# Attention among a tile's rows, with transposed scores and the maximum carried as a row of the contraction

## The chip, the cores and the metric

One Trainium2 chip (trn2), one core. The time is the device time of one execution in microseconds (us), the median of the runs; a single execution under the hardware profiler gives the trace. TensorE (PE), VectorE (DVE), ScalarE (ACT), GpSimd (POOL) and SyncE (SP) each work through an order of their own and meet through semaphores.

## The reference, cut to what matters

The reference is twelve residual blocks on `x` of 16 sequences x 100 tokens x 256. Three of them hold a self-attention with 16 heads of 16:

```python
def _L1_attn_ref(x, ...):            # latent attention, causal
    k_eff = (W_dq.T @ W_uq.T @ W_uk).reshape(nh, hs, n_kvl)
    c_kv = x @ W_dkv.T
    q = (x @ W_dq.T @ W_uq.T).reshape(B, T, nh, hs)
    q_lat = jnp.einsum('bqhd,hdl->bhql', q, k_eff)
    attn = jnp.einsum('bhql,bkl->bhqk', q_lat, c_kv) / sqrt(hs)
    attn = softmax(where(causal, attn, -inf))
...
def _L2_ffn_ref(hidden_states, ...): # 16 query heads, 8 key and value heads
    scores = jnp.einsum('sbhd,tbhd->bhst', q, k) / sqrt(HEAD_DIM)
    attn = softmax(where(causal[None, None], scores, NEG))
    attn_out = jnp.einsum('bhst,tbhd->sbhd', attn, v).reshape(S, B, H)
...
def _L3_attn_ref(x, ...):            # no mask, a relative term of every key
    content = jnp.einsum('bhid,bhjd->bhij', q, k)
    rel = jnp.einsum('bhid,rd->bhir', q, rel_emb)
    scores = (content + pad(rel)) / sqrt(dh)
    out = jnp.einsum('bhij,bhjd->bhid', softmax(scores), v)
```

In the second one the sequences are the attended axis, so attention runs among the 16 sequences at each of the 100 tokens.

## The kernel before

The class `SelfAttention` (L1051 to L1177) does the attention of three stages: `latent_attention` (L1180, 16 items of 100 rows, a causal mask), `moe_transformer` (L2699, 13 items, tiles of 128 rows of eight tokens by 16 sequences, the last of 64, a mask that allows only rows of the same token) and `relative_attention` (L2458, 16 items of 100 rows, no mask). This document calls them the latent, the token-grouped and the relative stage. Every item takes two steps, one for each half of 8 heads; so the loops have 32, 26 and 32 steps, and some more at the end that empty the pipe.

Each stage first makes transposed queries and keys for all rows (chunks of 400 columns, `qT`, `kT` or `qkT`; 256 rows as two halves of 128), evacuated from PSUM by ACT and DVE in turn. Then the loop runs. Every engine has the loop written out in its own function (`tensor`, `scalar`, `vector`), and the order within a step is that of the code; nothing is reordered later. `Turns` hands out PSUM banks in a ring: `claim` makes PE wait until the bank's last reader has freed it, `full` and `emptied` are the semaphores on either side. Four single banks and two pairs (for scores) exist.

A step, before:

- `vector_keys` (L1136, DVE, once an item, two operations): keys times a head mask, so that one matmul of 128 contraction rows gives four heads' scores side by side.
- `tensor_scores` (L1086, PE): two such fp32 matmuls over 4 heads (400 or 512 columns), each followed in masked stages by a bf16 matmul of an identity with the mask (L1091). An fp32 matmul shows as two passes in the trace.
- `vector_max` (L1148, L1151, DVE): maximum of each head's row and its product with -0.25.
- `scalar_exp` (L1125, ACT): eight exponentials, one a head, with that bias and a running sum.
- `tensor_transposes` (L1101, PE): eight transposes of the probabilities of the step before, copied out by DVE (`vector_transposed`, L1157, L1163).
- `tensor_out` (L1113, PE): eight fp32 matmuls with the transposed probabilities as the stationary operand and 16 columns of values, for the step two before; DVE scales the result (`vector_out`, L1174).
- values (L380, `gemm`) once an item; the output's transposes and projection in the relative stage, its transposes (L2764) in the token-grouped one; and in the latent and relative stage the next block's norm (`k.nxt`), whose reciprocal root for groups of four items runs on POOL (L244).

PE's order in a step is: values (even steps), scores, the norm's transposes, output of step n-2, transposes of step n-1.

Of the kernel before, what the change touches and what calls it, by code (L numbers as in the profile page):

```python
# [1050 lines left out]
class SelfAttention:  # L1051
# [3 lines left out]
    def __init__(self, k, s, items, width_of, mask=None):  # L1055
        self.k, self.items, self.width_of, self.mask = k, items, width_of, mask
        n = self.n = width_of(0)
        self.head_mask, self.head_mask_loaded = s.plain("head_features")
        self.keys, self.probs = s.ring("keys_by_head", 2, [P, HEADS, n]), s.ring("probs", 3, [P, 8, n])
        self.small, self.pT = s.ring("softmax_small", 5, [P, 4, 8]), s.ring("probsT", 2, [P, 8, n])  # L1060
        self.out = s.ring("heads_out", 3, [P, D])
        self.keys_done, self.shift_done = s.flag("keys_by_head_done"), s.flag("neg_max_done")
        if mask is not None:
            self.table, self.table_loaded = s.plain(mask)
            self.mask_table, self.ident = s.sb("mask_bf16", [P, 4, n], BF16), s.sb("ident_bf16", [P, P], BF16)
            self.mask_set = s.flag("mask_set")
        self.one, self.two = Turns(k.singles), Turns(k.pairs)

    def steps(self):
        return range(2 * self.items + 4)  # L1070

    def vector_mask(self):
        k, dve, n = self.k, self.k.nc.vector, self.n
        dve.wait_ge(*self.table_loaded.at(1))
        dve.tensor_copy(self.mask_table[0:n], self.table[0:n, :].unsqueeze(1).broadcast_to([n, 4, n])
                        ).then_inc(self.mask_set.tick(), 1)
        dve.tensor_copy(self.ident[:], k.ident[:]).then_inc(self.mask_set.tick(), 1)

    def tensor_scores(self, step, qT, cols):
        pe, i, half = self.k.nc.tensor, step // 2, step % 2  # L1080
        n = self.width_of(i)
        bank = self.two.claim(pe, ("scores", step))
        pe.wait_ge(*self.keys_done.at(2 * i + half + 1))
        for q in range(2):
            h0, out = 8 * half + 4 * q, bank.t[0:n, q, 0:4 * n].rearrange("p (h s) -> p h s", h=4)
            ins = pe.matmul(out, qT[:, half, cols], self.keys[i % 2][:, h0:h0 + 4, 0:n], start=True,  # L1086
                            stop=self.mask is None)
            if self.mask is not None:
                if step == 0 and q == 0:
                    pe.wait_ge(*self.mask_set.at(2))  # L1090
                ins = pe.matmul(out, self.ident[0:n, 0:n], self.mask_table[0:n, :, 0:n], start=False, stop=True)  # L1091
        ins.then_inc(bank.full, 1)

    def tensor_transposes(self, step):
        pe, n = self.k.nc.tensor, self.width_of(step // 2)
        for q in range(2):
            bank = self.one.claim(pe, ("probsT", step, q))
            if q == 0:
                pe.wait_ge(*self.two.emptied(("scores", step)))
            for h in range(4):  # L1100
                ins = pe.transpose(bank.t[0:n, h * n:(h + 1) * n], self.probs[step % 3][0:n, 4 * q + h, 0:n],  # L1101
                                   self.k.ident[0:n, 0:n])
            ins.then_inc(bank.full, 1)

    def tensor_out(self, step, value_of):
        pe, i, half = self.k.nc.tensor, step // 2, step % 2
        n = self.width_of(i)
        bank = self.one.claim(pe, ("out", step))
        pe.wait_ge(*self.one.emptied(("probsT", step, 1)))
        if half == 0:  # L1110
            pe.wait_ge(*self.one.emptied(("values", i)))
        for h in range(8):
            ins = pe.matmul(bank.t[0:n, h * 16:(h + 1) * 16], self.pT[step % 2][0:n, h, 0:n],  # L1113
                            value_of(i, 8 * half + h), start=True, stop=True)
        ins.then_inc(bank.full, 1)

    def scalar_exp(self, step):
        act, n = self.k.nc.scalar, self.width_of(step // 2)
        sm, p = self.small[step % 5], self.probs[step % 3]
        S = self.two.tile(("scores", step))[0:n, :, 0:4 * n].rearrange("p q (h s) -> p q h s", h=4)  # L1120
        act.wait_ge(*self.shift_done.at(step + 1))
        if step >= 3:
            act.wait_ge(*self.one.full(("probsT", step - 3, 1)))
        for h in range(8):
            ins = act.activation(p[0:n, h, 0:n], S[:, h // 4, h % 4, :], ACT.Exp, bias=sm[0:n, 1, h:h + 1],  # L1125
                                 scale=0.25, accum_out=sm[0:n, 2, h:h + 1])
        ins.then_inc(self.two.free(("scores", step)), 1)

    def vector_keys(self, i, kT, cols):
        dve, n = self.k.nc.vector, self.width_of(i)  # L1130
        if i == 0:
            dve.wait_ge(*self.head_mask_loaded.at(1))
        if i >= 2:
            dve.wait_ge(*self.two.full(("scores", 2 * i - 3)))
        for c in range(DC):
            dve.tensor_tensor(self.keys[i % 2][:, 8 * c:8 * c + 8, 0:n],  # L1136
                              kT[:, c, cols].unsqueeze(1).broadcast_to([P, 8, n]),
                              self.head_mask[:].unsqueeze(2).broadcast_to([P, 8, n]),
                              ALU.mult).then_inc(self.keys_done.tick(), 1)

    def vector_max(self, step):
        k, dve, n = self.k, self.k.nc.vector, self.width_of(step // 2)
        sm = self.small[step % 5]
        S = self.two.tile(("scores", step))[0:n, :, 0:4 * n].rearrange("p q (h s) -> p q h s", h=4)
        dve.wait_ge(*self.two.full(("scores", step)))
        if step >= 5:
            dve.wait_ge(*self.one.emptied(("out", step - 5)))
        dve.tensor_reduce(sm[0:n, 0, :].rearrange("p (q h) -> p q h", q=2), S, AX.X, ALU.max  # L1148
                          ).then_inc(k.dve_step.tick(), 1)
        dve.wait_ge(*k.dve_step.now())  # L1150
        dve.tensor_scalar(sm[0:n, 1, :], sm[0:n, 0, :], -0.25, None, ALU.mult).then_inc(self.shift_done.tick(), 1)  # L1151

    def vector_transposed(self, step):
        k, dve, n = self.k, self.k.nc.vector, self.width_of(step // 2)
        sm, pT = self.small[step % 5], self.pT[step % 2]
        dve.wait_ge(*self.two.emptied(("scores", step)))
        dve.reciprocal(sm[0:n, 3, :], sm[0:n, 2, :]).then_inc(k.dve_step.tick(), 1)  # L1157
        if step >= 2:
            dve.wait_ge(*self.one.full(("out", step - 2)))
        for q in range(2):  # L1160
            key = ("probsT", step, q)
            dve.wait_ge(*self.one.full(key))
            dve.tensor_copy(pT[0:n, 4 * q:4 * q + 4, 0:n],  # L1163
                            self.one.tile(key)[0:n, 0:4 * n].rearrange("p (h s) -> p h s", h=4)
                            ).then_inc(self.one.free(key), 1)

    def vector_out(self, step, wait_out_used):
        dve, i, half = self.k.nc.vector, step // 2, step % 2
        n, sm, key = self.width_of(step // 2), self.small[step % 5], ("out", step)
        dve.wait_ge(*self.one.full(key))  # L1170
        dve.wait_ge(*self.one.emptied(("probsT", step, 1)))
        if half == 0 and i >= 3:
            wait_out_used(i - 3)
# [2024 lines left out]
```

## Time and profile before

| | |
|---|---|
| median of 3 runs | 4055.15 us (4053.99 to 4060.82) |
| the profiled execution | 4054.54 us, its span 4053.2 us |
| PE busy over the span | 3218.6 us, 79% |
| DVE, ACT, POOL busy | 2147.7, 1481.0, 648.0 us |
| mean granted clock of PE | 0.888 |
| the chain of work that ended last, by engine | PE 57%, issue 15%, DVE 13%, ACT 6%, POOL 5%, DMA 2% |
| of it L1086, L1113, L1101, L1136 | 3%, 3%, 1%, 1% |

Busy time is a sum over the whole span, the chain a walk back from the last instruction. The three loops that the change touches take some 500 us of the 4053. The granted clock is a share of PE's full 2.4 GHz; the records show two levels, 1.00 and 0.50, and a stretch's mean lies between them. In a timeline row the first number is the start, the second the time to the end of the last instruction in the row; consecutive starts give what a group occupies, since matmuls overlap at their ends.

### The profile page before, as it was taken

The page shows a single profiled execution, that of the slowest core. Times are in us where ns is not written, and L with a number is a line of the kernel's source. Part 1 is how long each engine was busy: PE and PEld are TensorE (multiplying, and loading weights), DVE is VectorE, ACT ScalarE, POOL GpSimd, SP SyncE. Part 2 cuts the span into 40 slices and gives each one's busy share as a digit, 9 for nine tenths or more (in the row PEclk, how much of TensorE's full clock was granted, in tenths as well). Part 3 has the DMA queues.
Part 4 walks back from the last instruction along what each step waited for, and adds up shares of the span by engine and source line. Part 5 has one row for each costly group of instructions (what it writes and reads, how often), then busy time and mean ns, then how long its engine had stood idle before and what let it go on. Part 6 is the DMA issues. An engine that isn't in the chain of part 4 may idle for free.

```text
span 4053.2 us, 61886 instructions
## 1 busy us (share of the span) xinstructions
PE 3218.6 (79%) x23302; PEld 2446.0 (60%) x23302; DVE 2147.7 (53%) x5101; ACT 1481.0 (37%) x4414; POOL 648.0 (16%) x512
## 2 busy tenths in 40 slices
PE   6995585887999998498787768826855869999996
PEld 3664473555777776255566655625843657777774
DVE  4666302664666665723566765643434755545453
ACT  1121131443444444411344444404422535555452
POOL 2332102001222322000000000030021002222231
PEclk9997697887999999788888989957877989999998
DMA  2002282001000000010000000023310010000000
GB/s 81 1 1 65 89 273 79 1 1 64 9 13 9 13 9 2 22 37 1 28 17 16 16 12 1 1 77 105 109 35 27 1 53 9 12 9 12 8 5 25
DMA packets 94133, 136.56 MB, mean 34 GB/s; under 512 B 14898, under 2 KB 72186, under 8 KB 93712
## 3 DMA queue, kind: packets, MB, share of 16 engines
q1 hardware_dynamic: 87696, 124.65, 9.7%
q0 software_dynamic: 6144, 7.96, 0.7%
q8 instruction: 189, 3.10, 0.3%
q14 instruction: 104, 0.85, 0.1%
HBM read 116.44 MB, written 18.02 MB: 33 GB/s over the span
## 4 chain that ended last, share of the span: by engine, by line
PE 57%; issue 15%; DVE 13%; ACT 6%; POOL 5%; DMA 2%; POOLq 1%; SPq 0%; ACTq 0%; DVEq 0%
PE bank L380 36%; PE scores L1418 3%; PE scores L1086 3%; PE bank L1444 3%; PE bank L1430 3%; PE bank L1113 3%; PE bank L1828 2%; PE bank L1101 1%; DVE keys_by_head L1136 1%; DVE o L614 1%; POOL rstd L244 1%; POOL L_expert_in L897 1%; ACT probs L1529 1%; POOL gathered L913 1%; DVE probs L1611 1%
## 5 line engine op out<-in xcount | busy, mean ns | idle before, releaser
L1681 POOL TENSOR_TENSOR probs<-probs,softmax_small 100x722 f32<-100x722 f32 x256 | 356.0, 1391 | 957.8 <-DVE softmax_small L1622 957.8
L380 PE MATMUL bank<-Wv_hi,context_hi_lo 128*128 128x512 f32 (+3 forms) x960 | 324.0, 386 | 57.2 <-DVE context_hi_lo L1558 35.4
L1125 ACT ACTIVATE probs<-scores,softmax_small 100x100 f32<-100x100 f32 (+2 forms) x720 | 240.5, 361 | 281.5 <-DVE softmax_small L1151 281.5
L380 PE MATMUL bank<-context_hi_lo,Wk_hi 128*128 128x362 f32 x1152 | 322.1, 361 | 6.7 <-DVE probsT L1977 3.7
L244 POOL TENSOR_TENSOR rstd<-rstd,minus_half 100x4 f32<-100x4 f32 x56 | 56.8, 1014 | 1472.9 <-DVE rstd L231 1472.5
L1529 ACT ACTIVATE probs<-probs,softmax_small 100x361 f32<-100x361 f32 x256 | 150.8, 591 | 290.0 <-DVE softmax_small L1611 290.0
L380 PEld LDWEIGHTS bank<-Wv_hi,context_hi_lo 128*128 128x128 f32 (+1 forms) x960 | 173.9, 185 | 103.5 <-issue 51.7
L380 PEld LDWEIGHTS bank<-context_hi_lo,Wk_hi 128*128 128x128 f32 x1152 | 194.2, 190 | 33.6 <-DVE probsT L1977 4.7
L1430 PE MATMUL bank<-ident,probs 100*128 100x100 f32 (+1 forms) x1536 | 194.0, 262 | 9.2 <-POOL probs L1681 5.0
L1444 PE MATMUL bank<-probsT,values 128*64 128x100 f32 (+1 forms) x3072 | 191.0, 259 | 12.1 <-ACT probsT L1538 10.0
L1529 ACT ACTIVATE probs<-scores,softmax_small 100x361 f32<-100x361 f32 x256 | 141.7, 560 | 141.7 <-DVE softmax_small L1616 141.7
L1418 PE MATMUL scores<-kT,qT 64*100 64x362 f32 x1536 | 189.6, 351 | 0.0
L1444 PEld LDWEIGHTS bank<-probsT,values 128*64 128x64 f32 (+1 forms) x3072 | 141.5, 138 | 79.7 <-issue 78.9
L380 PE MATMUL bank<-context_hi_lo,Wk_lo 128*128 128x362 f32 x576 | 188.9, 328 | 0.0
L308 PE MATMUL bank<-ident,xn 100*128 100x100 f32 x384 | 55.8, 304 | 166.4 <-ACT xn L251 98.6
L380 PE MATMUL bank<-Wv_lo,context_hi_lo 128*128 128x512 f32 (+3 forms) x480 | 180.7, 377 | 0.0
L1113 PEld LDWEIGHTS bank<-values,probsT 100*100 100x100 f32 (+2 forms) x1440 | 159.8, 188 | 29.6 <-issue 24.7
L251 ACT ACTIVATE xn<-x,rstd 100x256 f32<-100x256 f32 x96 | 52.5, 597 | 341.5 <-DVE rstd L233 341.5
L1430 PEld LDWEIGHTS bank<-ident,probs 100*128 100x128 f32 (+1 forms) x1536 | 150.4, 152 | 43.4 <-issue 7.4
L1113 PE MATMUL bank<-values,probsT 100*100 100x16 f32 (+2 forms) x1440 | 156.9, 251 | 8.4 <-DVE probsT L1163 7.4
L1894 ACT ACTIVATE probs<-scores,neg_max 100x361 f32<-100x361 f32 x256 | 123.6, 564 | 96.3 <-DVE neg_max L1969 96.3
L1629 DVE COPY probsT<-bank 128x400 f32<-128x400 f32 x256 | 145.8, 569 | 24.2 <-PE bank L1430 16.2
(387 smaller groups left out, 7236.4 us busy)
## 6 DMA issues: line engine op xcount, KB each, us to landing
w<-in_L_ffn_W SPq DMA_DIRECT2D x32, 1024.0 KB, 6.2
contextT<-in_ctxT SPq DMA_DIRECT2D x64, 361.0 KB, 3.0
w<-in_L_ffn_moe_w SPq DMA_DIRECT2D x16, 1024.0 KB, 9.5
L_expert_in<-zero SPq DMA_DIRECT2D x8, 500.0 KB
expert_in<-L_expert_in SPq DMA_DIRECT2D x8, 500.0 KB
L_expert_out<-expert_out SPq DMA_DIRECT2D x8, 500.0 KB
L_xattn_Wq<-in_L_xattn_Wq SPq DMA_DIRECT2D x2, 1024.0 KB
L_xattn_Wo<-in_L_xattn_Wo SPq DMA_DIRECT2D x2, 1024.0 KB
```

The costliest lines, as they stand in the source:

```text
L244: pool.tensor_tensor(rstd, rstd, k.minus_half[0:T, 0:GB], ALU.pow).then_inc(self.s["rstd_done"], 1)
L380: ins = pe.matmul(out, lhsT, rhs, start=(i == 0), stop=(i == len(pairs) - 1))
L1086: ins = pe.matmul(out, qT[:, half, cols], self.keys[i % 2][:, h0:h0 + 4, 0:n], start=True, stop=self.mask is None)
L1113: ins = pe.matmul(bank.t[0:n, h * 16:(h + 1) * 16], self.pT[step % 2][0:n, h, 0:n], value_of(i, 8 * half + h), start=True, stop=True)
L1125: ins = act.activation(p[0:n, h, 0:n], S[:, h // 4, h % 4, :], ACT.Exp, bias=sm[0:n, 1, h:h + 1], scale=0.25, accum_out=sm[0:n, 2, h:h + 1])
L1418: ins = pe.matmul(slot.t[0:T, i, 0:S2 + 1], q[turn % QRING][rows, x, cols], kT[n % KRING][rows, y, :], start=(step == 0), stop=(step == 2))
L1430: ins = pe.transpose(bank.t[0:kn, (2 * j + i) * T:(2 * j + i + 1) * T], probs[n % 4][0:T, i, k0:k0 + kn], k.ident[0:T, 0:T])
L1444: ins = pe.matmul(bank.t[i * HD:(i + 1) * HD, 0:T], v[b % 2][0:kn, kc, (2 * u + i) * HD:(2 * u + i + 1) * HD], pT[n % 2][0:kn, kc, i, :], ...
L1529: ins = act.activation(p[0:T, i, :], source[:, i, :], ACT.Exp, bias=sm[0:T, 1, i:i + 1], scale=-1.0 if masked else 1.0, accum_out=sm[0:T, ...
L1629: dve.tensor_copy(pT[n % 2][0:kn, 0:KC - 1], one.tile(key)[0:kn, 0:2 * (KC - 1) * T] .rearrange("p (c i t) -> p c i t", i=2, t=T)).then_in ...
L1681: pool.tensor_tensor(p, p, small[n % 5][0:T, 3, :].unsqueeze(2).broadcast_to([T, 2, S2]), ALU.mult).then_inc(normalised.tick(), 1)
L1894: ins = act.activation(probs[n % 4][0:T, i, :], S[0:T, i, 0:S2], ACT.Exp, bias=top[n % 4][0:T, i:i + 1], scale=1.0)
```

## The change

Queries and keys are written twice during the projections, once for even and once for odd heads: `q` as query times 0.25 times the parity of its head, `keys` as key times parity plus a constant row (`marker`), which lies in a strip's rows of the other parity, where the masked queries and keys are zero. A strip is 32 contraction rows: two heads. Scores come from 32-row matmuls, four strips by two parities, in place of the 128-row ones. The maximum (negated, DVE) is written into a zeroed tile `top` at the columns that belong to the free row, turned by two PE transposes (`tensor_max`), and added to the queries (`vector_queries`, DVE). Multiplied with the constant row of the keys it shifts the transposed scores, which are made with keys as the stationary operand in the next step's call of `tensor_scores`. One exponential over 8 heads then writes the transposed probabilities; a column of ones in the values gives the sums. The eight transposes of the probabilities, their copies and the key products are gone.

The core of the diff (the same pattern of calls stands in all three stages; the relative one passes `tensor_out` as `between`, and has its biases folded into the projections):

```diff
+    def vector_tables(self):
...
+        for tile in self.top:
+            dve.memset(tile[:], 0.0).then_inc(self.cleared.tick(), 1)
+        for tile in self.values:
+            dve.memset(tile[:, :, self.HD:], 1.0).then_inc(self.cleared.tick(), 1)
...
+    def tensor_scores(self, step, cols, wait_inputs, between=None):
...
+        if self.halves(step):
+            n, c = self.width_of(step // 2), step % 2
+            slot = two.claim(pe, ("scores", step))
+            wait_inputs(step // 2)
...
+        if self.halves(step - 1):
+            n, c = self.width_of((step - 1) // 2), (step - 1) % 2
+            slot = two.claim(pe, ("scoresT", step - 1))
+            pe.wait_ge(*self.one.emptied(("max", step - 1)))
...
+        for first in range(2):
             if self.mask is not None:
...
+                for slot, n, turned, _ in parts:
+                    fixed, moving = (self.hidden, self.idents) if turned else (self.idents, self.hidden)
+                    for b in range(2):
+                        pe.matmul(self.scores_of(slot.t, n)[:, 2 * b + (first ^ turned), :], fixed[0:n, 0, 0:n],
+                                  moving[0:n, 0:2, 0:n], start=True, stop=False)
+            if first:
+                if between is not None:
+                    between()
+                pe.wait_ge(*self.strips_done.now())
+            for e in range(2):
+                for b in range(2):
+                    for slot, n, turned, operands in parts:
+                        j = 2 * b + (first ^ turned)
+                        fixed, moving = operands(slice(j * self.STRIP, (j + 1) * self.STRIP), e)
+                        last[turned] = pe.matmul(self.scores_of(slot.t, n)[:, j, e * n:(e + 1) * n], fixed, moving,
+                                                 start=self.mask is None, stop=self.mask is None or e == 1)
+            if not first:
+                last[parts[-1][2]].then_inc(self.strips_done.tick(), 1)
...
+        act.activation(self.pT[step % 3][0:n, :, 0:n].rearrange("p (j e) t -> p j e t", e=2),
+                       self.scores_of(self.two.tile(("scoresT", step)), n).rearrange("p j (e t) -> p j e t", e=2),
+                       ACT.Exp).then_inc(self.two.free(("scoresT", step)), 1)
...
+        dve.tensor_tensor(self.q_max[step % 2][:, :, 0:n],
+                          self.one.tile(key)[:, 0:2 * n].rearrange("p (e t) -> p e t", e=2),
+                          self.q[:, step % 2, :, cols(step // 2)], ALU.add).then_inc(self.one.free(key), 1)
...
+            for n in range(2 * B + 3):
+                att.tensor_scores(n, cols, wait_inputs)
+                if att.halves(n - 2):
+                    att.tensor_out(n - 2, lambda h: h)
+                if att.halves(n) and n % 2 == 0:
+                    values(n // 2)
+                if att.halves(n):
+                    att.tensor_max(n)
+                if last_of(n) >= 0:
+                    k.nxt.tensor(last_of(n), one)
```

On DVE the new order in a step is: maximum, the addition to the queries, output scaling of step n-2, then the residual and the norm. The loop's first step needs only the first chunk's queries and keys.

## Rows read from the trace of the kernel before

**Rows 1.** Windows: us, busy (x) PE, PEld, DVE, ACT, POOL; PEclk, DMA, GB/s.

```profile
727.90:911.42 183.52, 154.39 (x922) 110.56 (x923) 116.77 (x259) 87.44 (x488) 3.02 (x3) 0.80 0.00 1
2471.30:2609.59 138.29, 119.26 (x756) 88.86 (x756) 95.91 (x165) 69.03 (x382) 0.00 (x0) 1.00 0.00 1
3112.49:3287.77 175.28, 142.91 (x965) 107.21 (x965) 126.48 (x287) 82.27 (x468) 3.02 (x3) 0.92 0.00 1
```

**Rows 2.** Timeline, PE, a latent step: start, us, engine line, operation, [idle before].

```profile
749.14 0.33 PE L1091 MATMUL scores<-mask_bf,ident_bf 100*100 100x400 bf16 x1
749.31 0.84 PE L1086 MATMUL scores<-keys_by_head,qT 128*100 128x400 f32 x2
749.99 0.33 PE L1091 MATMUL scores<-mask_bf,ident_bf 100*100 100x400 bf16 x1
750.41 1.56 PE L1113 MATMUL bank<-values,probsT 100*100 100x16 f32 x16
751.81 0.87 PE L1101 MATMUL bank<-ident,probs 100*100 100x100 f32 x8
752.52 0.60 PE L380 MATMUL bank<-v_eff,c_kvT 128*100 128x256 f32 x2
754.55 0.89 PE L1086 MATMUL scores<-keys_by_head,qT 128*100 128x400 f32 x2 [1.43 <-DVE keys_by_head L1136]
```

**Rows 3.** Timeline, PE, the same loop where the clock is at 0.50.

```profile
731.32 2.73 PE L1113 MATMUL bank<-values,probsT 100*100 100x16 f32 x16
733.89 1.55 PE L1101 MATMUL bank<-ident,probs 100*100 100x100 f32 x8
```

**Rows 4.** Timeline, DVE and ACT, in the step of rows 2.

```profile
750.36 0.99 DVE L1148 TENSOR_REDUCE softmax_small<-scores 100x8 f32<-100x800 f32 x1
...
752.45 1.06 DVE L1163 COPY probsT<-bank 100x400 f32<-100x400 f32 x2
...
751.59 0.34 ACT L1125 ACTIVATE probs<-scores,softmax_small 100x100 f32<-100x100 f32 x1 [1.04 <-DVE softmax_small L1151]
```

**Rows 5.** Timeline, PE, strips in two other stages (L454, L1796) and their neighbours.

```profile
202.15 0.95 PE L454 MATMUL scores<-qkT 64*100 64x100 f32 x16
203.03 0.48 PE L380 MATMUL bank<-Wv_hi,xnT_hi_lo 128*100 128x512 f32 x1
...
2203.14 1.22 PE L1808 MATMUL bank<-ident,probs 100*128 100x100 f32 x12
2204.29 0.76 PE L1796 MATMUL scores<-kT,queries_by_parity 32*100 32x362 f32 x12
```

**Rows 6.** Timeline, PE, a step of the token-grouped stage.

```profile
2502.74 1.85 PE L1113 MATMUL bank<-values,probsT 128*128 128x16 f32 x16
2504.45 1.07 PE L1101 MATMUL bank<-ident,probs 128*128 128x128 f32 x8
```

**Rows 7.** Timeline, operations of a kind the change adds: DVE, ACT.

```profile
3111.02 0.42 DVE L2572 TENSOR_TENSOR values<-bank,L_bv 100x256 f32<-100x256 f32 x1 [1.13 <-PE bank L380]
...
716.72 0.51 ACT L1262 ACTIVATE kT<-bank 128x400 f32<-128x400 f32 x1 [0.84 <-PE bank L380]
```

**Rows 8.** Windows, latent loop, three stretches; columns as in rows 1.

```profile
783.90:787.20 3.30, 1.24 (x14) 1.17 (x14) 3.08 (x9) 1.45 (x6) 0.00 (x0) 1.00 0.00 0
...
790.90:794.00 3.10, 3.10 (x6) 1.39 (x7) 0.73 (x1) 0.00 (x0) 0.00 (x0) 0.50 0.00 0
794.20:807.60 13.40, 10.82 (x91) 8.46 (x89) 11.08 (x26) 8.01 (x48) 0.00 (x0) 1.00 0.01 1
```

**Rows 9.** Timeline, DVE and PE, the first steps of two loops.

```profile
718.05 1.89 DVE L1136 TENSOR_TENSOR keys_by_head<-kT,head_features 128x800 f32<-128x800 f32 x2
...
719.19 0.89 PE L1086 MATMUL scores<-keys_by_head,qT 128*100 128x400 f32 x2 [1.41 <-DVE keys_by_head L1136]
...
3102.31 2.90 PE L1086 MATMUL scores<-keys_by_head,qkT 128*100 128x400 f32 x8 [1.61 <-DVE keys_by_head L1136]
```

**Rows 10.** Timeline, DVE, the head of the latent stage.

```profile
690.34 0.37 DVE L1075 CAST mask_bf<-causal 100x400 bf16<-100x400 f32 x1 [8.04 <-DMA causal<-in_causal]
```

More of the change, by code:

```diff
@@ L1058, in __init__ @@
         self.head_mask, self.head_mask_loaded = s.plain("head_features")
[L1059 to L1062, printed above, removed]
+        self.q, self.keys = (s.sb(f"{name}_by_parity", [P, DC, 2, B * T]) for name in ("queries", "keys"))
@@ L1088, in tensor_scores @@
             if self.mask is not None:
-                if step == 0 and q == 0:
+                if step == 0:
                     pe.wait_ge(*self.mask_set.at(2))
-                ins = pe.matmul(out, self.ident[0:n, 0:n], self.mask_table[0:n, :, 0:n], start=False, stop=True)
-        ins.then_inc(bank.full, 1)
[L1094 to L1103, printed above, removed]
+                for slot, n, turned, _ in parts:
[3 more added lines that the diff above has]
+                                  moving[0:n, 0:2, 0:n], start=True, stop=False)
@@ L1118, in scalar_exp @@
         act, n = self.k.nc.scalar, self.width_of(step // 2)
-        sm, p = self.small[step % 5], self.probs[step % 3]
-        S = self.two.tile(("scores", step))[0:n, :, 0:4 * n].rearrange("p q (h s) -> p q h s", h=4)
-        act.wait_ge(*self.shift_done.at(step + 1))
+        act.wait_ge(*self.two.full(("scoresT", step)))
         if step >= 3:
[L1123 to L1139, printed above, removed]
+            act.wait_ge(*self.one.full(("out", step - 3)))
@@ L1145, in vector_max @@
         dve.wait_ge(*self.two.full(("scores", step)))
[L1146 to L1157, printed above, removed]
-        if step >= 2:
[L1159 to L1165, printed above, removed]
+        if step == 0:
+            dve.wait_ge(*self.cleared.at(2))
@@ L2526, in scalar, with project @@
         def scalar():
+            def project(name, g, m):
+                key = (name, g, m)
+                if name == "q":
+                    act.wait_ge(*one.full(key))
+                    for e in range(2):
+                        act.activation(att.q[:, m, e, g * GC:(g + 1) * GC], one.tile(key)[:, 0:GC], ACT.Identity,
+                                       bias=q_bias[:, m, e:e + 1], scale=att.scaled_parity[:, e:e + 1]
+                                       ).then_inc(one.free(key), 1)
```

665 lines of the change are left out of this document (385 added, 280 removed).

## The prediction

> **What bounds the kernel now.** I read the page first (three stages share the class that changes), then one line per attention loop from the windows view, then PE's and DVE's own rows of single steps. A step is one half (8 heads) of an item; the windows run from the third step's first score to the last step's, so 29, 23 and 29 steps [rows 1]: 183.52 / 29 = 6.33 us a step in the latent stage, 138.29 / 23 = 6.01 in the token-grouped stage, 175.28 / 29 = 6.04 in the relative one. PE is busy 84%, 86% and 82% of them, DVE 64 to 72%, ACT 47 to 50%: PE's order sets the step, and the loops are the place to cost the change. The granted clock is 0.80, 1.00, 0.92 there, so PE stood at its full level (2.4 GHz) for 60%, 100% and 84% of the time and at the half level for the rest.
>
> At the full level a latent step runs without a gap on PE [rows 2]: 750.41 to 751.81 is 1.40 for the 16 passes of the output matmuls (0.088 each), 751.81 to 752.52 is 0.71 for 8 transposes, two score passes of 400 columns take 0.68 (749.31 to 749.99) and a mask matmul 0.17 (749.14 to 749.31). In every second step PE then idles 1.43 because DVE makes the next item's keys by head. At the half level the same output takes 2.57 (731.32 to 733.89, 0.16 a pass) [rows 3], so even passes of 16 columns, which are mostly loads of the stationary operand, nearly double; I double everything on PE. DVE's own times don't change with it: maximum 0.99, two copies 1.06 [rows 4]. ACT's 8 exponentials of 0.34 a step [rows 4] are 2.7 of the 6 us.
>
> **The change part by part.** *Removed:* two key products an item (1.89, [rows 9]) with PE's 1.43 behind them, 8 transposes (0.71), DVE's two copies (1.06) and small multiply, 7 of 8 exponentials with their accumulator reads. The full-contraction score matmuls go: four passes of 400 columns at 0.34 [rows 2] are 1.36.
>
> *Added on PE, per step:* eight matmuls of 32 rows for the scores, eight for the transposed ones of the step before, in two groups of 8 (16 passes) with 200-column masks ahead of each. Strips in the trace of before do run beside each other: 16 passes of 64-row strips take 0.88 (202.15 to 203.03), eight rounds of 0.088 plus 0.18 [rows 5]. With four strips at once a group is 4 x 0.088 + 0.18 = 0.53. Going from full matmuls to strips costs 12 x 0.088 = 1.06 against 1.15 (2203.14 to 2204.29), that is 0.09 [rows 5]; the 0.18 holds a switch in and one out. The trace shows no 32-row fp32 strips: the bounds are all 16 passes one after another (16 x 0.088 = 1.41) and four at once (0.35). I take 0.35, as the nearest row has its two strips fully side by side. Masks of 200 columns are half of 0.17, four a group: 0.34. A latent step's two groups make 1.74, plus 0.09 for the new wait between them.
> The Trainium skill, page "TensorEngine Tiling (Array Packing)", section "Key Properties", says that a change of tiling mode drains TensorE. This speaks against a change that switches four times a step in the masked stages and agrees with the row's 0.09; if switches were free, the sum would be about 31 us lower.
>
> *The new chain.* A step's transposed scores need the maximum in the queries. After the output (1.40, which hides DVE's maximum of 0.99) PE does two transposes (0.18, 0.16 to their end), DVE adds the row to the queries, and the whole next score call waits for it at its head, so nothing of PE's order can fill that gap but the next norm. Handing over from PE to DVE takes 0.04 (749.99 + 0.33 [rows 2] to the maximum at 750.36 [rows 4]), from DVE to PE 0.19 (718.05 + half of 1.89 to 719.19 [rows 9]). The addition over 200 columns isn't in the trace; 256 columns out of PSUM take 0.42 [rows 7], so 0.37 (between 0.2 and 0.42). Together 0.60. The queue behind: output scaling, the residual and the norm stand behind this addition on DVE, the values' copy behind the exponential on ACT; the single Exp over 800 columns is at most twice the 400-column activation's 0.51 [rows 7], 1.0, and has a whole step for it.
>
> *Sums.* Latent, full level: 1.74 + 0.09 + 1.40 + 0.18 + 0.16 + 0.60 + values 0.21 (0.43 every second step) + 0.3 for the norm's group wait and transposes = 4.7. Half level: groups 2 x (0.68 + 0.67 + 0.29) = 3.3, output 2.57, transposes 0.55, DVE 0.60, values 0.43, the norm mostly beside them: 7.6. Token-grouped (128 columns; a pass 1.71 / 16 = 0.107 [rows 6]): groups 2.1, output 1.71, transposes 0.4, DVE 0.65, values and the output's own transposes 0.35: 5.2, half level 9.3. Relative (no masks; the output stands between the groups, so the maximum, 0.99 + 0.17, comes after both and is exposed in odd steps): 2 x 0.53 + 1.40 + 1.16 + 0.34 + 0.60 + 0.3 = 4.85, the last term for values, projection and norm; half level 1.9 + 2.57 + 1.16 + 0.55 + 0.60 + 1.0 = 7.8.
>
> *The clock decides between them.* If PE were always at the full level, the loops would give 29 x 1.63 + 23 x 0.81 + 29 x 1.19 = 100 us; always at the half level they would cost 29 x 1.27 + 23 x 3.3 + 29 x 1.76 = 164. In the latent loop before, a stretch of 3.3 us at the full level with PE busy for 1.24 of it is followed by the half level; one of 3.1 us at the half level, busy all through with score passes, is followed by 13.4 us at the full level [rows 8]. So idle stretches lose the level, and long unbroken runs of streaming passes bring it back. The change shortens these runs: before, transposes and scores stand next to each other (0.71 + 1.36 + 0.34 at the full level, twice that at the half level); after, the output passes of 16 columns stand between groups that drain, and every step has 0.6 of idle. So I take lower shares at the full level than before: 45% for latent (60%), 65% for the token-grouped stage, which keeps masks and the widest tiles (100%), and 40% for the relative one, which has no masks (84%). This is a choice, not a row. A step's mean is 1 / (share / full + (1 - share) / half): 5.95, 6.15, 6.27. The loops: 29 x (5.95 - 6.33) = -11; 23 x 0.14 = +3; 29 x 0.23 = +7; together -1.
> The Trainium skill, page "TensorE: Matmul & The Clock Gate", section "LDWEIGHTS (loading the stationary operand)", gives a load as its columns divided by 1.2 in ns, whatever the clock: 83 ns for 100 columns. The half-level row disagrees, 0.16 a pass [rows 3]. By the page the output would keep 1.33 at either level, and the sum would be about 4008.
>
> *Around the loops.* The key products leave the start: PE's idle before the first score was 1.41 in the latent stage and 1.61 in the relative one [rows 9], and I take 1.8 for the wider tiles between them: -4.8. Filling and emptying the pipe loses the exponentials (8 x 0.34 against about 1.0) and gains the maximum's way through PE and DVE (0.34 + 0.60) and one more score call, about -1 a stage. Projections now write two parity copies each: at most 6 activations of 0.51 [rows 7] a chunk in place of 3 (3.1 us), beside PE's 16 passes of 0.34 (5.4 us); I count nothing, 2 us a stage if that cover is too thin. The tables (clears, reductions) stand at the head of DVE's order, where the mask's cast ends an idle of 8.04 on its DMA [rows 10]; the loads hide most of it: +1.5 in all. Sum -8 + 1.5 = -6.5.
> Total: 4054.5 (the profiled run, 0.6 below the median of the runs) - 1 - 6.5 = **4047**.
>
> **The rivals.** *R1, the clock holds.* With the shares as before (60, 100, 84%) the steps are 5.55, 5.2 and 5.16, and the loops give 23 + 19 + 26 = 67: 3981. For it: PE stays about as busy by the windows' measure (4.1 of 4.7 us). Against: scores, masks and transposes, the streaming passes, shrink from 2.4 to 1.6 a step. At the full level throughout it would be 3948.
> *R2, the clock falls (slower).* Short strip passes don't bring the full level back: at 15% in all three loops the steps are 6.96, 8.3 and 7.15, +18 + 53 + 32 = +103: 4151. The place is the three loops, the price the half level's 7.6, 9.3 and 7.8 a step; it decides from a common share of about 46% downwards, where loops and starts together just break even.
> *R3, the strips don't overlap.* Then the change doesn't do what it says: 32 passes in a row cost 2.1 more a step (2.6 at 128 columns); even at the full level throughout 4054.5 - 100 + 58 x 2.1 + 23 x 2.6 - 6.5 = 4130, and more below it. Against it: the two-at-once row.
>
> **How the numbers follow.** The forecast, 4047, has 0.40, with a range of its own of 4015 to 4080 (ten points of share in all three loops are 26 us); R1 0.35; R2 0.19; R3 0.06. A difference of 0.2% (8 us) is about what a measurement of this kernel can tell from no change. Faster than 4047: R1 and 0.15 of the forecast's 0.40, 0.50; within 0.2%: 0.13; slower: R2, R3 and the rest, 0.37. The 80% range reaches into both rivals: 3960 to 4125.
>
> **What would show it.** Right: loop steps near 6 us with the clock between 0.65 and 0.85; at the full level 4.5 to 5 us a step; groups of 16 strip passes within 0.6; PE idle 0.6 a step on the queries' addition; the first score straight after the projections. Wrong: a loop's granted clock above 0.9 (R1) or below 0.65 (R2), a group of strips over 1.2 us (R3), a step at the full level that waits for ACT, or DVE late with the maximum because the norm or the output scaling stands ahead of it.

## The result, and the profile after

The changed kernel takes 4167.94 us (median of 4 runs, 4163.91 to 4170.93), the kernel before 4056.04 beside it: a ratio of 1.0273, 95% interval 1.0258 to 1.0287. It is 112 us slower; 4047 was forecast, with a range to 4125. The profiled execution took 4163.91 us, its span is 4162.6 (before 4053.2), its mean granted clock 0.842 (before 0.888).

The windows of the three loops, from the third step's maximum to the last step's (29, 23 and 29 steps), columns as in [rows 1]:

```profile
731.29:961.37 230.08, 214.35 (x1737) 175.93 (x1737) 68.97 (x173) 34.46 (x53) 3.02 (x3) 0.50 0.00 1
2520.83:2691.25 170.42, 158.19 (x1405) 124.33 (x1405) 46.60 (x93) 31.07 (x46) 0.00 (x0) 0.72 0.00 1
3189.45:3393.34 203.89, 178.31 (x1606) 142.88 (x1606) 76.48 (x198) 32.92 (x51) 3.02 (x3) 0.62 0.00 1
```

A step takes 7.93, 7.41 and 7.03 us where [rows 1] give 6.33, 6.01 and 6.04. DVE's busy time fell by about two fifths or more and ACT's by more than half, as the change meant them to; PE's rose, at a clock of 0.50, 0.72 and 0.62 in place of 0.80, 1.00 and 0.92. By the same instruction in both traces (the maximum) the loops account for +46.7, +32.8 and +30.1, together 109.6 of the 109.4 us between the spans; the rest sums to nothing: -0.3 up to the first loop, +0.7 between the first two, -6.0 before the third, +5.4 behind it.

A latent step of the changed kernel, at the half level like all of them (PE's timeline). The L1145 rows are strips; a round is four of them that start together, and a group is four rounds, with its masks (L1134) ahead of it. Of the first group the first round is shown:

```profile
801.84 2.85 PE L1169 MATMUL bank<-values_and_one,probsT 100*100 100x17 f32 x16
804.53 0.57 PE L1157 MATMUL bank<-ident,neg_max 100*128 100x100 f32 x2
805.65 0.54 PE L1134 MATMUL scores<-mask_bf,idents_bf 100*100 100x200 bf16 x2 [0.55 <-DVE queries_and_max L1200]
805.99 0.54 PE L1134 MATMUL scores<-idents_bf,mask_bf 100*100 100x200 bf16 x2
806.46 0.48 PE L1145 MATMUL scores<-keys_by_parity,queries_by_parity 32*100 32x100 f32 x1
806.46 0.48 PE L1145 MATMUL scores<-queries_and_max,keys_by_parity 32*100 32x100 f32 x1
806.47 0.48 PE L1145 MATMUL scores<-keys_by_parity,queries_by_parity 32*100 32x100 f32 x1
806.48 0.48 PE L1145 MATMUL scores<-queries_and_max,keys_by_parity 32*100 32x100 f32 x1
...
807.39 0.57 PE L1134 MATMUL scores<-mask_bf,idents_bf 100*100 100x200 bf16 x2
...
809.17 2.85 PE L1169 MATMUL bank<-values_and_one,probsT 100*100 100x17 f32 x16
```

Four strips start within 0.02 us: they do run side by side. The idle on the queries is 0.55, and PE has no other in this step; what makes the step long is that every pass takes about twice its time. The output takes 2.69 (801.84 to 804.53) and the score call, that is both groups, 3.52 (805.65 to 809.17).

The same step where the level is full, in the token-grouped loop (128 columns), by its maxima on DVE:

```profile
2617.48 1.23 DVE L1189 TENSOR_REDUCE neg_max<-scores 128x8 f32<-128x1024 f32 x1 [3.07 <-PE scores L1145]
2622.70 1.23 DVE L1189 TENSOR_REDUCE neg_max<-scores 128x8 f32<-128x1024 f32 x1 [2.21 <-PE scores L1145]
2628.57 1.23 DVE L1189 TENSOR_REDUCE neg_max<-scores 128x8 f32<-128x1024 f32 x1 [2.14 <-PE scores L1145]
```

5.22 and 5.87, on average 5.55 against 6.01 before: at the full level the changed step is the shorter one. Its score call on PE:

```profile
2620.19 0.38 PE L1134 MATMUL scores<-mask_bf,idents_bf 128*128 128x256 bf16 x2 [0.61 <-DVE queries_and_max L1200]
2620.41 0.38 PE L1134 MATMUL scores<-idents_bf,mask_bf 128*128 128x256 bf16 x2
...
2621.38 0.39 PE L1134 MATMUL scores<-mask_bf,idents_bf 128*128 128x256 bf16 x2
...
2622.57 1.96 PE L1169 MATMUL bank<-values_and_one,probsT 128*128 128x17 f32 x16
```

Two groups with their masks, 1.19 each.

### The profile page after: what moved, and what is told of

Same layout as the page of the kernel before. It is cut to its first block, busy times and chain, and to the rows that moved or that the text cites. A ratio compares the mean times of both kernels' runs of the same rounds, so it can differ in the third digit from the quotient of the medians.

```text
span 4162.6 us, 65265 instructions
## 1 busy us (share of the span) xinstructions
PE 3364.2 (81%) x25630; PEld 2593.1 (62%) x25630; DVE 1997.2 (48%) x4872; ACT 1336.5 (32%) x3106; POOL 648.0 (16%) x512
## 4 chain that ended last, share of the span: by engine, by line
PE 59%; issue 15%; DVE 12%; POOL 5%; ACT 5%; DMA 2%; POOLq 1%; SPq 0%; ACTq 0%; DVEq 0%
PE bank L380 36%; PE bank L1169 5%; PE scores L1145 4%; PE scores L1496 3%; PE bank L1522 3%; PE bank L1508 3%; PE scores L1134 2%; PE bank L1906 2%; DVE o L614 1%; POOL rstd L244 1%; POOL gathered L913 1%; POOL L_expert_in L897 1%; ACT probs L1607 1%; PE bank L1157 1%; DVE probs L1689 1%
## 5 line engine op out<-in xcount | busy, mean ns | idle before, releaser
L1169 PE MATMUL bank<-values_and_one,probsT 100*100 100x17 f32 (+2 forms) x1440 | 231.3, 309 | 0.0
L1169 PEld LDWEIGHTS bank<-values_and_one,probsT 100*100 100x100 f32 (+2 forms) x1440 | 222.1, 255 | 14.1 <-issue 10.8
L1178 ACT ACTIVATE probsT<-scores 100x800 f32<-100x800 f32 (+2 forms) x90 | 79.2, 880 | 435.8 <-PE scores L1145 435.8
L1189 DVE TENSOR_REDUCE neg_max<-scores 100x8 f32<-100x800 f32 (+2 forms) x90 | 94.3, 1048 | 258.2 <-PE scores L1145 257.9
L1145 PE MATMUL scores<-keys_by_parity,queries_by_parity 32*100 32x100 f32 (+2 forms) x1440 | 165.6, 364 | 5.9 <-DVE queries_and_max L1200 5.7
L1145 PE MATMUL scores<-queries_and_max,keys_by_parity 32*100 32x100 f32 (+2 forms) x1440 | 169.6, 369 | 0.0
```

Of the source, the lines that this page charges most:

```text
L1145: last[turned] = pe.matmul(self.scores_of(slot.t, n)[:, j, e * n:(e + 1) * n], fixed, moving, start=self.mask is None, stop=self.mask is N ...
L1169: ins = pe.matmul(bank.t[0:n, h * w:(h + 1) * w], self.pT[step % 3][0:n, h, 0:n], self.values[i % 3][0:n, value_of(8 * half + h), :], star ...
L1189: dve.tensor_reduce(self.top[step % 2][0:n, self.HD:2 * P - self.HD].rearrange("p (e x) -> p x e", e=2) [:, 0::self.STRIP, :], self.scores ...
```

## The experiments

Theory A: the loss is PE's granted clock. Rival B: it is PE's own added passes, switches and waits, and the clock only goes along. All ratios are to the kernel before on the same chip; steps and clocks are those of the one profiled execution, in the order latent, token-grouped, relative, while the time is the median of all. The spread is wide where the level comes and goes: e5's ten executions took 4036 to 4070 us (4036 in the profiled one), e11's ten 4067 to 4118 (4080), e8's four 4074 to 4112 (4112).

| run | us | ratio (95%) | step | clock |
|---|---|---|---|---|
| before | 4056.04 | | 6.33, 6.01, 6.04 | 0.80, 1.00, 0.92 |
| changed | 4167.94 | 1.0273 (1.0258 to 1.0287) | 7.93, 7.41, 7.03 | 0.50, 0.72, 0.62 |
| e1 | 4083.14 | 1.006 (1.0043 to 1.0078) | 6.96, 6.07, 6.32 | 0.65, 0.95, 0.85 |
| e2 | 4187.28 | one execution | 7.66, 7.73, 7.13 | 0.54, 0.71, 0.63 |
| e3 | 4136.59 | one execution | 6.45, 7.81, 7.11 | 0.50, 0.52, 0.61 |
| e4 | 4121.03 | 1.0145 (1.0102 to 1.0188) | 7.13, 5.46, 7.67 | 0.51, 0.90, 0.56 |
| e5 | 4056.93 | 1.0 (0.9983 to 1.0018) | 6.10, 6.03, 5.59 | 0.71, 0.90, 0.98 |
| e6 | 4040.46 | 0.9949 (0.9932 to 0.9966) | 5.62, 5.98, 6.16 | 0.93, 1.00, 0.90 |
| e7 | 4050.42 | 0.9983 (0.997 to 0.9995) | 6.36, 5.92, 5.65 | 0.69, 0.87, 0.98 |
| e8 | 4096.91 | 1.0075 (1.0051 to 1.0099) | 7.10, 5.78, 6.85 | 0.52, 0.86, 0.65 |
| e9 | 3989.44 | 0.9844 (0.9818 to 0.987) | 4.43, 6.02, 5.52 | 1.00, 0.85, 0.99 |
| e10 | 4106.32 | one execution | 6.25, 6.94, 7.03 | 0.86, 0.95, 0.86 |
| e11 | 4090.35 | 1.009 (1.006 to 1.012) | 6.34, 5.78, 6.93 | 0.60, 0.86, 0.63 |

**e1, more work.** In each score call, ahead of the wait:

```diff
...
+                for d in range(4):
+                    pe.matmul(slot.t[0:n, d % 2, 0:4 * n].rearrange("p (h s) -> p h s", h=4), self.idents[0:n, 0, 0:n],
+                              self.idents[0:n, :, 0:n], start=True, stop=True)
             pe.wait_ge(*self.one.emptied(("max", step - 1)))
...
```

> The changed kernel, with four more bf16 matmuls of 400 columns (identity by identities, overwritten afterwards) in each score call, ahead of the wait for the maximum's queries, in all three loops. They are pure extra work: 0.17 us each at the full clock, 0.34 at the half one, where PE now idles 0.55. Theory A (the loss is PE's granted clock; at the full level the changed step is shorter than before's): the latent loop goes from a clock of 0.50 to over 0.95, steps of about 4.6, 5.7 and 5.2 us in place of 7.9, 7.4 and 7.0, time 3960 to 4000. Rival B (the loss is PE's own added passes, switches and waits; the clock only accompanies it): the extra work adds 0.1 to 0.8 a step, 4175 to 4230.

Needless work made the kernel 85 us faster, and each loop's step shorter. Rival B falls by this. But 4083 is not the 3960 to 4000 of theory A either, since the latent loop held the level for only a third of its length. The windows of its two parts:

```profile
794.54:936.77 142.23, 141.62 (x1070) 115.05 (x1068) 39.77 (x101) 19.66 (x30) 2.01 (x2) 0.50 0.00 1
734.85:794.54 59.69, 57.98 (x785) 48.07 (x786) 29.09 (x73) 15.05 (x23) 1.01 (x1) 1.00 0.01 2
```

At 1.00 the steps take 4.31 and 5.03 (odd, even), 4.67 on average: the changed step with some added work, against 5.1 (4.28 and 5.94) before at the same level. After the fall the level doesn't return in 142 us, although PE is busy for 141.62 of them: here busy time alone did not bring it back. Nor does the longest idle decide: the loop kept the level over an idle of 1.08 us (before 778.63) and lost it after one of 0.63 (before 794.02).
The Trainium skill, page "TensorE: Matmul & The Clock Gate", section "Part 1: The HAM clock gate", says that a monitor of how busy PE has been sets the clock. The trace agrees that what PE does sets it; these 142 us at a busy share of 99.6% and 0.50 show that busy, as a profile counts it, doesn't do.

**e2, a push at the start.** e1's matmuls in two steps only:

```diff
+            if step in (2, 3):
...
+                for d in range(24):
...
```

> The changed kernel with the same extra matmuls only in the third and fourth step of each loop, 24 in each (4 us at the full clock, 8 at the half one). It asks whether the fall of the clock while the pipe fills is the whole loss of the latent loop. A1 (once at the full level, the loop keeps it): the latent loop stays at 1.00 for most of its length, about 80 us gained there. A2 (the loop's own passes are too thin to hold it): the clock falls again within 10 to 30 us of the burst, the loop's mean stays under 0.6, and the time is 4175 to 4205 for the added 24 to 48 us less a little. B expects no difference but the added work.

It came out as A2 has it. The latent loop's windows behind the burst:

```profile
735.23:759.12 23.89, 22.27 (x274) 17.95 (x273) 7.71 (x18) 4.12 (x6) 0.00 (x0) 1.00 0.01 2
759.12:961.74 202.62, 189.08 (x1541) 155.07 (x1542) 61.34 (x156) 30.34 (x47) 3.02 (x3) 0.50 0.00 1
```

The burst brings the full level, and the loop loses it some 24 us later and never finds it again. So the fall in the filling (the loop's first steps, while the pipe fills) is not the whole loss: the loop cannot keep the level. Between the burst and the fall stand two steps of the changed latent loop at the full level without added work, 4.36 (747.62 to 751.98) and 4.81, on average 4.59:

```profile
747.62 1.58 PE L1178 MATMUL bank<-values_and_one,probsT 100*100 100x17 f32 x16
749.06 0.37 PE L1166 MATMUL bank<-ident,neg_max 100*128 100x100 f32 x2
749.98 0.34 PE L1143 MATMUL scores<-mask_bf,idents_bf 100*100 100x200 bf16 x2 [0.55 <-DVE queries_and_max L1209]
...
750.96 0.37 PE L1143 MATMUL scores<-mask_bf,idents_bf 100*100 100x200 bf16 x2
...
751.98 1.58 PE L1178 MATMUL bank<-values_and_one,probsT 100*100 100x17 f32 x16
```

**e3, less work.** The masks are left out:

```diff
-            if self.mask is not None:
...
+            if False:
                 for slot, n, turned, _ in parts:
...
```

> The changed kernel without the mask matmuls of the scores in the latent and the token-grouped stage: this part of the computation is left out. It takes work off PE: eight passes of 200 (256) columns a step and two of four switches. B: both loops gain, the latent step from 7.9 to about 6.3, the token-grouped one from 7.4 to about 6.2; 4095 or less. A: the latent loop, at the half level anyway, gains as much, but in the token-grouped one the masks are what keeps PE streaming; its clock falls from 0.72 to about 0.5 and its step stays at 7.4 to 7.8 although a fifth of its work is gone; about 4115 to 4125.

```profile
730.00:917.05 187.05, 169.05 (x1505) 142.89 (x1506) 68.78 (x174) 34.47 (x53) 3.02 (x3) 0.50 0.01 1
2477.80:2657.33 179.53, 166.79 (x1221) 144.28 (x1221) 46.65 (x92) 31.09 (x46) 0.00 (x0) 0.52 0.00 1
```

It came out as A has it: the latent loop, at 0.50 already, gains 1.5 a step; the token-grouped one has about a fifth of its work less and is slower, 7.81 against 7.41, as its clock falls from 0.72 to 0.52. The total, 4136.59, is above the 4115 to 4125 of A, in part by the relative loop, which nothing was done to (+0.08 a step) and by a token-grouped step at the upper end.

**e4, the waits.** All masks ahead of the wait, in four matmuls, then both groups (in the relative stage the output ahead of the wait):

```diff
...
+            for slot, n, turned, _ in parts:
...
+                for b in range(2):
+                    pe.matmul(self.scores_of(slot.t, n)[:, 2 * b:2 * b + 2, :].rearrange("p a (e s) -> p a e s", e=2),
+                              fixed[0:n, 0, 0:n], moving[0:n, :, 0:n].rearrange("p (a e) s -> p a e s", e=2),
+                              start=True, stop=False)
+        if between is not None:
+            between()
+        if self.halves(step - 1):
+            pe.wait_ge(*self.one.emptied(("max", step - 1)))
         for first in range(2):
...
```

> The changed kernel with PE's order altered: all masks of a score call (four matmuls of 400 columns in place of eight of 200) stand ahead of the wait for the queries with the maximum, then both groups of strips; in the relative stage the output stands there in their place. No work is added; PE's idle of 0.55 a step is covered and two switches go. B (waits and switches are the loss): 0.85 a step in the masked loops, 0.5 in the relative one, 4100 to 4115 and the same clocks. A: the same if the clock stays; below 4060 if the longer unbroken run of masks and strips brings the full level back.

4121, near B's 4100 to 4115, but by other ways: the latent step lost the 0.8 at the same clock; the token-grouped one lost 1.95 as its clock went from 0.72 to 0.90 (at the full level its steps, 4.49 and 5.20, are 0.70 shorter than the changed kernel's 5.55; the rest goes to the level); the relative one got longer (7.67) at 0.56. In the latent loop, whose clock stayed, the wait and the two switches are worth what was expected of them, 0.80 for 0.85; in the other two the level changes as well.

**e5 and e6, both kernels with work added where they idled.** e5 takes e4's order for the two masked loops with two extra matmuls a step, e1's four and some in the wait for the maximum for the relative loop, and ten while the pipe fills. e6 is the kernel before with:

```diff
+        if self.mask is not None and n == T and half == 0:
...
+            for d in range(6):
+                pe.matmul(bank.t[0:n, d % 2, 0:4 * n].rearrange("p (h s) -> p h s", h=4), self.ident[0:n, 0:n],
+                          self.mask_table[0:n, :, 0:n], start=True, stop=True)
         pe.wait_ge(*self.keys_done.at(2 * i + half + 1))
```

> The changed kernel with extra matmuls where runs e1 and e4 left the clock to fall. Latent and token-grouped loop: the order of e4 (all masks before the wait) and two extra 400-column matmuls a step; relative loop: the changed order with four extra a step and, in odd steps, eight of 200 columns where PE waits for the maximum; all three: ten in the second to fourth step, where the pipe fills. If the loss is the clock: latent at 0.95 or more with steps of 4.0 to 4.5 us, token-grouped 0.95 and 5.0 to 5.3, relative above 0.92 and 5.3 to 5.9; time 3965 to 4010, below both kernels. If the latent loop's passes are too thin even so, it falls back to 0.50 and 7.5 a step: 4060 to 4080. If work and waits are the loss, the extra work makes it slower than e4: 4130 or more.

> The kernel before, with six extra bf16 matmuls of 400 columns in every second step of the latent loop, ahead of the wait for the keys by head, where PE idled 1.43 us. It asks what the kernel before loses to the clock in the same loop. Clock theory: the latent loop's clock goes from 0.80 to over 0.95 and its step from 6.33 to about 5.1 to 5.3; 4020 to 4030. If the clock is not what a step there hangs on, the same or slightly slower: 4055 to 4065.

e6: the kernel before lost to the clock as well; its latent step goes to 5.62 at 0.93, short of the 5.1 to 5.3 expected, and the kernel gains 0.5% (16.5 us), about half of the 25 to 35 expected. e5: the relative loop does as forecast (0.98, 5.59), the token-grouped one falls short (0.90, 6.03), and the latent one doesn't hold (0.71), so that 4056.93 lies well above the 3965 to 4010 of the clock's case. Where it first falls (at 775.61), its timeline shows DVE's maximum behind the norm's group and PE waiting for it:

```profile
773.23 0.16 DVE L233 SCALAR_TENSOR_TENSOR rstd<-mv,rstd 100x4 f32<-100x4 f32 x1 [1.18 <-POOL rstd L244]
773.31 0.73 DVE L237 TENSOR_SCALAR xn<-x,mv,rstd 100x256 f32<-100x256 f32 x2
773.95 0.99 DVE L1206 TENSOR_REDUCE neg_max<-scores 100x8 f32<-100x800 f32 x1
...
775.09 0.36 PE L1174 MATMUL bank<-ident,neg_max 100*128 100x100 f32 x2 [1.40 <-DVE neg_max L1206]
```

**e7 to e9, that idle taken away.** e7 splits the norm's group on DVE: its first operation stays, the rest follows the next step's maximum.

```diff
                 if att.halves(n):
                     att.vector_max(n)
+                k.nxt.vector_end()
...
-                    k.nxt.vector(b)
+                    k.nxt.vector(b, split=True)
```

> Run e5 with one cause of a fall taken away: in e5 the latent loop's clock fell after the step in which DVE's maximum stood behind the norm's group, which waits for POOL's reciprocal root (PE idle 1.40). Here DVE issues only the first operation of the group there and the rest after the next step's maximum, in the latent and the relative loop; the token-grouped loop has one extra matmul a step. If such idle of PE is what loses the level: latent clock 0.95 or more in place of 0.71, step 4.2 to 4.5 (6.1 in e5), token-grouped 5.4 to 5.7, relative 5.4 to 5.6; time 3965 to 4000. If the clock falls by the thinness of the output's passes alone, latent stays at 0.70 to 0.75 and 6.0: 4030 to 4055.

The latent clock stayed at 0.69, and the token-grouped step (5.92) and the relative one (5.65) are a little above what was expected. By the expectation the thin passes would have done it; but the trace at the fall shows another idle in its place, which ACT causes: the exponential that frees the bank stood behind two activations of the norm.

```profile
784.43 0.51 PE L1153 MATMUL scores<-idents_bf 100*100 100x400 bf16 x2 [1.48 <-ACT probsT L1211]
...
782.48:785.89 3.41, 1.93 (x23) 1.29 (x26) 1.29 (x5) 1.81 (x3) 0.00 (x0) 1.00 0.02 5
785.89:789.30 3.41, 3.34 (x41) 2.92 (x35) 0.99 (x1) 0.84 (x1) 0.00 (x0) 0.50 0.00 0
```

(The last two rows are windows. All five falls from the full level in e5's and e7's loop, behind the filling, come with such an idle, of 1.34 to 1.48 us.) e9 moves these activations behind the next step's exponential:

```diff
-                if last_of(n) >= 0:
-                    k.nxt.scalar(last_of(n))
+                if last_of(n - 1) >= 0:
+                    k.nxt.scalar(last_of(n - 1))
+            k.nxt.scalar(B - 1)
```

> Run e7 with the idle of PE that was left there taken away: in the step after the norm's group ACT's exponential stood behind two activations of the norm, and PE idled 1.48 for the bank it frees. Here ACT does the norm's activations after the next step's exponential, in the latent and the relative loop. If it is such idle that loses the level: latent clock over 0.9 (0.69 in e7), step 4.2 to 4.6, time 3980 to 4015. If the thin passes lose it anyway: latent stays near 0.7 and 6.2, 4040 to 4055.

```profile
733.25:861.78 128.53, 124.10 (x1688) 99.63 (x1688) 68.38 (x173) 34.09 (x52) 3.02 (x3) 1.00 0.01 2
2416.15:2554.63 138.48, 134.14 (x1317) 100.84 (x1339) 46.61 (x92) 31.07 (x46) 0.00 (x0) 0.85 0.01 1
3054.70:3214.65 159.95, 153.56 (x1871) 122.23 (x1872) 76.12 (x197) 33.05 (x51) 3.02 (x3) 0.99 0.01 2
```

The latent loop runs at 1.00 throughout, 4.43 a step, with no idle of PE over 0.63 us, and the kernel takes 3989.44 us: 1.6% under the kernel before, 178 us under the changed one, with needless matmuls in it. (Of its five executions the profiled one took 3982 us; two took 4003 and 4006 at a lower mean clock, so the loops may not hold the level in each.)

**e8, e10, e11, order against streaming.** e8 is e7, and e11 is e9, without extra matmuls except while the pipe fills; e10 is e1 with eight in place of four.

> e7 without its extra matmuls except those of the second to fourth step. It asks whether order alone (masks before the wait, the norm's group split) keeps the level that the filling brings. If the extra streaming is needed: latent falls to 0.50 to 0.60, step 6.6 to 7.2, relative 0.55 to 0.65 and 6.9 to 7.6, token-grouped as in e4, 5.4 to 5.6; time 4095 to 4125. If order is enough: latent 3.9 to 4.2, time below 4000.

> Run e9 without its extra matmuls, but for those of the second to fourth step that help the filling. With the idle of the norm's group gone it asks whether order alone now holds the level. If idle was the whole cause: latent clock over 0.95, step 3.9 to 4.2 (4.43 in e9), 3975 to 3995. If the added streaming is needed as well: latent falls within a few steps of the filling and stays at 0.50 to 0.60 with 6.4 to 7.1 a step, relative 0.55 to 0.70 and 6.5 to 7.2; 4070 to 4110.

> Run e1 with eight extra matmuls a step in place of four: a larger dose of pure extra work (0.67 more a step at the full clock), order as changed. If the level is held by how much PE streams, the latent loop's clock goes from 0.65 in e1 to over 0.9, and its step, at the full level 5.2 to 5.5, comes out shorter than e1's 6.96 although it has more work; the other two loops, near the full level in e1, get longer by up to 0.7 a step; 4050 to 4080. If extra work only costs: 4110 or more.

Order alone doesn't hold the level: e11's latent loop loses it 32 us after its third step and averages 0.60. An idle is not needed for that: up to the fall PE is idle for 0.70 us in all, and for no more than 0.1 at a time.

```profile
730.85:763.26 32.41, 31.71 (x442) 25.49 (x446) 16.85 (x41) 8.23 (x12) 0.00 (x0) 1.00 0.01 2
763.26:914.60 151.34, 148.60 (x1197) 117.77 (x1194) 51.83 (x133) 25.89 (x40) 3.02 (x3) 0.51 0.01 1
```

e8 came out by its first alternative: latent 7.10 at 0.52, though the relative loop (6.85) is a little shorter and the token-grouped one (5.78) a little longer than said. In e10 the double dose raises the latent clock to 0.86 (over 0.9 was expected) and its step, with 0.67 more work, is 0.7 shorter than e1's:

```profile
730.32:780.72 50.40, 49.95 (x628) 41.45 (x629) 22.30 (x56) 11.27 (x17) 1.01 (x1) 1.00 0.01 2
780.72:831.91 51.19, 50.89 (x347) 40.09 (x346) 12.10 (x30) 5.84 (x9) 0.00 (x0) 0.50 0.01 1
831.91:911.63 79.72, 77.80 (x999) 64.04 (x997) 34.10 (x88) 17.37 (x27) 2.02 (x2) 1.00 0.01 2
```

With eight a step the level is lost once and comes back after 51 us at the half level, which it never does with four. The two other loops only pay for the added work, the token-grouped one with 0.87 a step and the relative one with 0.71 (up to 0.7 was expected), and the latent step is 6.25 where the full level would have given 5.2 to 5.5; so 4106 lies above the 4050 to 4080 forecast, close to the 4110 at which extra work would only cost, and it is the clocks, not the time, that tell the two apart.

In the latent loop, then, both count. Without added matmuls the level goes with no idle to speak of (e11); with two a step it goes at each idle of 1.3 to 1.5 us (e5, e7) and stays where these are gone (e9). What exactly sets off a fall is not shown: e10 lost the level with no longer idle than 0.40 us behind the filling.

## Why the prediction was wrong

**The step that failed** is the shares of time at the full level: 45, 65 and 40% taken, 0, 44 and 24% measured. With the prediction's own prices the measured shares give steps of 7.6, 6.9 and 6.8, that is 37 + 20 + 22 = 79 of the 110 us. The prediction called them a choice, and its own rows, read after the fact, spoke for a lower one. [rows 8] show the level coming back after a stretch in which PE did nothing but score and mask passes. No stretch of the changed latent step is like that one: the longest run at the half level is the score call of 3.52 us, with two groups of strips in it, between an output of 2.69 in passes of 17 columns and an idle of 0.55. The right question was not how much lower the share gets, but whether the level returns at all once lost; in the changed kernel, in e1 and in e2 it doesn't return in this loop, and with the twofold dose of e10 it does. R2 is what happened in kind: it named the place, the price of the half level and the sign, and had 0.19. That its total is so near (+103 for +110) is luck in part: loop by loop it says +18, +53 and +32, and the runs show +47, +33 and +30. The forecast had 0.40 for shares between those of R1 and R2 that no row gave.

**The term that was mis-sized** is a group of strips. In the token-grouped loop it takes 0.75 at the full level: 1.19 with its masks, and the masks are twice 0.22; the prediction had 0.61 (4 x 0.107 + 0.18). In e2's latent loop it is 0.64 (749.98 to 750.96 with its masks, less 0.34) against 0.53. The 0.18 came from a stretch with strips of 64 rows; with 32-row ones what a group takes beside its rounds is 0.1 to 0.15 more, twice a step. So the full-level step is 5.55 for 5.2 in the token-grouped loop. At the half level the latent step is 7.93 for 7.6, by the score call (3.52 for 3.28) and the output (2.69 for 2.57); the terms listed for it add up to 7.45, and the 0.15 that the sum has beside them is about what the norm costs. In the token-grouped loop two steps at the half level take 10.08 and 8.58 (the second at 0.53), 9.33 on average, for 9.3:

```profile
2546.86 1.23 DVE L1189 TENSOR_REDUCE neg_max<-scores 128x8 f32<-128x1024 f32 x1 [3.19 <-PE scores L1145]
2556.94 1.23 DVE L1189 TENSOR_REDUCE neg_max<-scores 128x8 f32<-128x1024 f32 x1 [4.07 <-PE scores L1145]
2565.53 1.23 DVE L1189 TENSOR_REDUCE neg_max<-scores 128x8 f32<-128x1024 f32 x1 [3.71 <-PE scores L1145]
```

Steps that are longer than the prediction's prices at the measured shares (7.93 for 7.6, 7.41 for 6.9, 7.03 for 6.8) make some 28 of the remaining 30 us; in the token-grouped and the relative loop the runs don't split them further.

**Around the loops**, -6.5 was taken and -0.2 measured. The key products' 1.4 to 1.8 at the starts did go: in all three stages the first scores follow the projections at once, and the stretch between the second and the third loop is 6.0 shorter. In the latent stage the clock falls at 721.75 in the filling, and the third step's maximum is only 0.3 earlier. Behind the relative loop PE stays at 0.50 for 45 us more (27 before), and this part is 5.4 longer.

**Right** were: strips side by side (R3 is out); the idle on the queries (0.55 to 0.61 for 0.60) with nothing to fill it; DVE and ACT off the path; latent and relative sums at the full level (4.59 in e2's two steps for 4.7; 4.77 in the one step of the relative loop at the full level for 4.85); loads that double at the half level (an output pass 0.168 in the changed kernel, 0.089 at the full level in e1). The warning that the maximum may come late behind the norm points at the idle that goes with e5's falls; the change's own latent loop loses the level in the filling, before the first norm's group.

**Open** stays why the relative loop in the changed order regains the level for single short stretches every 14 us and the latent one never does. The missing masks alone are not it, since e3's latent loop without them stays at 0.50 too; no run separates the relative loop's output between the groups, its projection and its longer values' passes.

## What to carry to other kernels

Where the granted clock in a loop isn't at one level throughout, cost each level by itself and ask of the changed loop which stretch would bring the full level back; a mean of shares hides that a loop may never return. Taking long passes away from PE and leaving short ones that are mostly loads can cost more than the work saved, and a run with needless matmuls in PE's idle is a cheap test of it, on the kernel before as well. With two needless matmuls a step, an idle of a microsecond and a half in one step of eight (the norm's group, first on DVE, then on ACT) made the difference between 6.36 and 4.43 us a step; without them, taking the idle away was not enough (6.34).

## What the runs showed of the hardware that was not expected

PE stayed at the half level for 142 us while it was busy 99.6% of the time (e1), and for the whole latent loop, 230 us at 93% (changed). It lost the full level after 32 us in which it was idle for 0.70 (e11). Taking a fifth of PE's work away lengthened a step from 7.41 to 7.81 us (e3), and adding 0.67 us a step shortened one from 7.93 to 6.96 (e1). Matmuls of 32 contraction rows start four at a time within 0.02 us and share one pass's duration, 0.17 a round at the half level.
